# Delta-rule recurrence across chunks: the output fold split by lane, with ScalarE's copies as the source of three lanes

**Profile.** One profiled execution on the slowest core, in us unless ns is written; L12 is line 12 of the kernel. 1 busy time (PEld: TensorE's weight loads), 2 busy tenths in 40 slices (PEclk: granted clock), 3 DMA queues, 4 the chain that ended last, 5 costly groups with the idle time before them and its releaser, 6 DMA issues. The chain is left out here.

```text
span 7230.1 us, 390863 instructions
## 1 busy us (share of the span) xinstructions
PE 5357.1 (74%) x157814; PEld 3932.2 (54%) x157814; DVE 5939.3 (82%) x7972; ACT 2261.3 (31%) x4461; POOL 2610.4 (36%) x1561
## 2 busy tenths in 40 slices
PE   6756666666666666666665688888888888887887
PEld 3344444444444444444443577777777777776664
DVE  6748999999999999999999677777777777777655
ACT  4453334333333333343343111111111111111523
POOL 4312222222222222222221355555555555555001
PEclk9968777777777777777776799999999999999999
DMA  3376666666666666666665577777777777777403
GB/s 97 110 277 197 180 189 197 180 188 191 186 190 195 178 193 182 186 197 181 187 189 151 165 228 226 229 227 228 228 228 229 229 226 229 229 228 215 141 20 104
DMA packets 1515480, 1379.31 MB, mean 191 GB/s; under 512 B 476304, under 2 KB 1243920, under 8 KB 1510704
## 3 DMA queue, kind: packets, MB, share of 16 engines
q1 hardware_dynamic: 1333680, 1209.12, 56.6%
q10 hardware_dynamic: 179200, 161.51, 7.0%
q0 software_dynamic: 2432, 6.89, 0.3%
HBM read 736.19 MB, written 641.01 MB: 190 GB/s over the span
## 5 line engine op out<-in xcount | busy, mean ns | idle before, releaser
L980 POOL TENSOR_TENSOR wc_k_sum<-wc_part_k 128x1024 f32<-128x1024 f32 x256 | 598.3, 2357 | 2666.0 <-DVE wc_part_k L1001 2666.0
L1398 POOL TENSOR_TENSOR ac_state<-ac_state,ac_decay 128x1024 f32<-128x1024 f32 x512 | 990.2, 1934 | 780.6 <-PE ac_p_h L1264 780.4
L1264 PE MATMUL ac_p_h<-ac_state,ac_kq_in 64*64 64x64 f32 x32768 | 730.4, 227 | 392.6 <-DVE ac_rest L1425 302.7
L1360 ACT ACTIVATE ac_u<-ac_p_u 128x256 f32<-128x256 f32 x1024 | 393.5, 384 | 1784.5 <-PE ac_p_u L1281 1623.4
L1420 DVE TENSOR_TENSOR ac_p_h<-ac_p_h,ac_g_in 128x512 f32<-128x512 f32 x1024 | 716.7, 700 | 246.4 <-PE ac_p_h L1264 193.9
L1264 PEld LDWEIGHTS ac_p_h<-ac_state,ac_kq_in 64*64 64x64 f32 x32768 | 617.4, 137 | 505.0 <-issue 504.4
L705 PE MATMUL wc_p_x<-wc_x_q,wc_now_q 128*128 128x256 f32 x1024 | 484.6, 627 | 493.3 <-DVE wc_part_k L1001 492.9
L1059 DVE TENSOR_TENSOR wc_ea<-wc_ea,wc_s_tmp 128x120 f32<-128x120 f32 (+14 forms) x960 | 817.0, 851 | 33.1
L1055 DVE TENSOR_TENSOR wc_s_tmp<-wc_ea 128x120 f32<-128x120 f32 (+14 forms) x960 | 815.0, 849 | 29.8
L1425 DVE TENSOR_TENSOR ac_rest<-ac_p_h,ac_v_in 128x512 f32<-128x512 f32 x1024 | 708.1, 692 | 156.3 <-PE ac_p_o L1309 129.9
L1437 DVE TENSOR_TENSOR ac_state<-ac_state,ac_p_m 128x512 f32<-128x512 f32 x960 | 654.6, 682 | 190.1 <-PE ac_p_m L1296 190.1
(11 more groups left out here) (242 smaller groups left out, 8042.7 us busy)
## 6 DMA issues: line engine op xcount, KB each, us to landing
qd<-wc_kq_t SPq DMA_DIRECT2D x256, 1024.0 KB, 5.8
ac_kq_in<-qd SPq DMA_DIRECT2D x1024, 256.0 KB, 3.9
kd<-wc_k_nat ACTq DMA_DIRECT2D x128, 1024.0 KB, 7.5
ac_k_in<-kd SPq DMA_DIRECT2D x256, 512.0 KB, 4.3
od<-wc_p_form SPq DMA_DIRECT2D x128, 512.0 KB, 3.7
td<-wc_t_form SPq DMA_DIRECT2D x128, 512.0 KB, 6.5
ac_t_in<-td SPq DMA_DIRECT2D x1024, 64.0 KB, 3.3
ac_p_in<-od SPq DMA_DIRECT2D x256, 256.0 KB
```

What stands on the lines that cost most here:

```text
L1264: last = pe.matmul(p_h[2 * C * l:2 * C * l + 2 * C, hi, at:at + DK], kq_in[q][rows, h, lo, :, :].rearrange("p x t -> p (x t)"), state[rows ...
L1398: po.tensor_tensor(part, part, decay[p][:, heads, :].rearrange("p h l -> p l h").unsqueeze(3) .broadcast_to([P, LO, 2 * HQ, DK]), ALU.mult ...
```

**Starting point.**

- time, median of three (lowest to highest): 7223.76 us (7222.84 to 7231.98)
- the profiled execution: 7231.89 us, span 7230.1 us, mean granted clock 0.848
- busy over the span: TensorE 74%, VectorE 82%, ScalarE 31%, GpSimd 36%
- L1309 is the fold; L1425 `rest`, all of its idle time before: 156.3 us, of it 129.9 until the fold's end
- L1264 `read_state`, idle before it: 392.6 us, of it 302.7 until `rest`
- DMA engines busy while the across stage runs: 73% from SyncE's queue

**Reference program.**

```python
def step(S, inp):
    q_t, k_t, v_t, b_g, b_beta = inp
    S = S * jnp.exp(b_g)[..., None, None]
    kv = jnp.einsum('mbhk,mbhkv->mbhv', k_t, S)
    dv = (v_t[None] - kv) * b_beta[..., None]
    S = S + k_t[..., :, None] * dv[..., None, :]
    o_t = jnp.einsum('mbhk,mbhkv->mbhv', q_t, S)
    return (S, o_t)
S0 = jnp.zeros((M, B, H, DK, DV), jnp.float32)
_, ys = jax.lax.scan(step, S0, (qt, kt, vt, gt, bt))
mode_w = jax.nn.softmax(mode_logits, axis=-1)
o = jnp.einsum('tmbhv,hm->bthv', ys, mode_w)
```

**Modification.** The fold is cut by the pair of `hi` and `e` (a lane) into four parts. The first, `read_first`, stands where the whole fold stood, in the first slot. ScalarE copies the other three lanes of each quarter of `rest` to a new buffer `kept`, and `read_kept` folds them from there, half of them at the end of the third slot and half at the end of the fourth. `add_out` stands after `solve(n, 0)` and `update(n - 1, 3)` instead of ahead of them. `rest` waits for the first part and for the copy of its quarter. The copy of the output waits for `folded`, now raised at the end of the fourth slot, and stands a turn later. SyncE's, GpSimd's and all other waits of VectorE are as before.

```diff
@@ -1130,6 +1130,7 @@
         k_s = [sb(f"k_s{h}", [P, CH, DK]) for h in range(2)]
         state = sb("state", [P, LO, H, DK])
         rest = [sb(f"rest{q}", [P, HI, E, HQ, DK]) for q in range(4)]
+        kept = [sb(f"kept{q}", [P, HI * E - 1, HQ * DK]) for q in range(4)]
         u = [sb(f"u{q}", [P, HI, HQ, DK]) for q in range(4)]
         o_out = sb("o_out", [P, 2 * DK])
         p_h, p_m = ps("p_h", [P, HI, 512]), ps("p_m", [P, LO, 512])
@@ -1138,10 +1139,10 @@
         loaded, cleared = sem("loaded"), sem("cleared")
         kq_loaded, t_loaded, p_loaded = four("kq_loaded"), two("t_loaded"), sem("p_loaded")
         k_loaded, g_loaded, decay_loaded, v_loaded = (two(x) for x in ("k_loaded", "g_loaded", "decay_loaded", "v_loaded"))
-        products, scaled, rest_ready, u_done, u_copied = (
-            sem(x) for x in ("products", "scaled", "rest_ready", "u_done", "u_copied"))
-        keys_scaled, updated, added, decayed, folded, out_done, o_copied, o_stored = (
-            sem(x) for x in ("keys_scaled", "updated", "added", "decayed", "folded", "out_done", "o_copied", "o_stored"))
+        products, scaled, rest_ready, rest_kept, u_done, u_copied = (
+            sem(x) for x in ("products", "scaled", "rest_ready", "rest_kept", "u_done", "u_copied"))
+        keys_scaled, updated, added, decayed, folded, first_read, out_done, o_copied, o_stored = (
+            sem(x) for x in ("keys_scaled", "updated", "added", "decayed", "folded", "first_read", "out_done", "o_copied", "o_stored"))
         pe_passed, sp_passed = sem("pe_passed"), sem("sp_passed")
         block = ctx.enter_context(nc.Block())
 
@@ -1299,18 +1300,6 @@
                                              start=True, stop=True, tile_position=(C * lo, DK * hi))
                 last.then_inc(updated, 1)
 
-            def read_out(n):
-
-                wait(rest_ready, n * 4 + 4)
-                wait(o_copied, n)
-                for e in range(E):
-                    for hi in range(HI):
-                        for q in range(4):
-                            last = pe.matmul(p_o[C * q:C * q + C, 0:2 * DK], fold[:, :],
-                                             rest[q][:, hi, e, :, :].rearrange("p h v -> p (h v)"),
-                                             start=hi == 0 and e == 0, stop=False, tile_position=(0, C * q), skip_group_check=True)
-                last.then_inc(folded, 1)
-
             def add_out(n):
                 wait(p_loaded, n * 16 + 16)
                 wait(u_copied, n * 4 + 4)
@@ -1319,36 +1308,64 @@
                         for q in range(4):
                             last = pe.matmul(p_o[C * q:C * q + C, DK * h:DK * h + DK],
                                              p_in[:, q * CQ + h * HI + hi, :], u[q][:, hi, h, :],
-                                             start=False, stop=hi == HI - 1,
+                                             start=False, stop=False,
                                              tile_position=(0, C * q), skip_group_check=True)
                 last.then_inc(out_done, 1)
 
-            def turn(n, first):
+            def read_first(n):
+
+                wait(rest_ready, n * 4 + 4)
+                wait(o_copied, n)
+                for q in range(4):
+                    last = pe.matmul(p_o[C * q:C * q + C, 0:2 * DK], fold[:, :],
+                                     rest[q][:, 0, 0, :, :].rearrange("p h v -> p (h v)"),
+                                     start=True, stop=False, tile_position=(0, C * q), skip_group_check=True)
+                last.then_inc(first_read, 1)
+
+            def read_kept(n, part, quarters):
+
+                if part == 0:
+                    wait(rest_kept, n * 4 + 8)
+                end = part == HI * E - 2
+                for q in quarters:
+                    last = pe.matmul(p_o[C * q:C * q + C, 0:2 * DK], fold[:, :], kept[q][:, part, :],
+                                     start=False, stop=end, tile_position=(0, C * q), skip_group_check=True)
+                if end:
+                    last.then_inc(folded, 1)
+
+            def turn(n, first=False):
                 before = None if first else n - 1
                 read_state(n, 0, first)
                 if not first:
-                    read_out(before)
+                    read_first(before)
                     solve(before, 3)
                     update(before, 2)
                 read_state(n, 1, first)
-                if not first:
-                    add_out(before)
                 solve(n, 0)
                 if not first:
                     update(before, 3)
+                    add_out(before)
                 read_state(n, 2, first)
                 solve(n, 1)
                 update(n, 0)
+                if not first:
+                    read_kept(before, 0, range(4))
+                    read_kept(before, 1, range(2))
                 read_state(n, 3, first)
                 solve(n, 2)
                 update(n, 1)
+                if not first:
+                    read_kept(before, 1, range(2, 4))
+                    read_kept(before, 2, range(4))
 
             turn(0, True)
             with pe.Fori(1, TURNS) as n:
-                turn(n, False)
-            read_out(TURNS - 1)
+                turn(n)
+            read_first(TURNS - 1)
             solve(TURNS - 1, 3)
             add_out(TURNS - 1)
+            for part in range(HI * E - 1):
+                read_kept(TURNS - 1, part, range(4))
 
         @block.scalar
         def _(act):
@@ -1359,19 +1376,41 @@
                     act.wait_ge(out_done, n)
                 act.activation(u[q][:, :, :, :].rearrange("p i h v -> p (i h v)"), p_u[:, 0:HI * HQ * DK], ACT.Copy).then_inc(u_copied, 1)
 
+            def keep(n, q):
+                act.wait_ge(rest_ready, n * 4 + (q + 1))
+                act.wait_ge(folded, n)
+                act.activation(kept[q][:, :, :].rearrange("p y x -> p (y x)"),
+                               rest[q][:, :, :, :, :].rearrange("p i e h v -> p (i e h v)")[:, HQ * DK:], ACT.Copy).then_inc(rest_kept, 1)
+
             def copy_o(n):
-                act.wait_ge(out_done, n + 1)
+                act.wait_ge(folded, n + 1)
                 act.wait_ge(o_stored, n * 16)
                 act.activation(o_out[:, :], p_o[:, 0:2 * DK], ACT.Copy).then_inc(o_copied, 1)
                 act.wait_ge(o_copied, n + 1)
                 act.dma_start(s["oo"][bass.ds(n, 1)].rearrange("o p c -> p (o c)"), o_out[:, :]).then_inc(o_stored, 16)
 
+            def turn(n, first=False, second=False):
+                if not first:
+                    if not second:
+                        copy_o(n - 2)
+                    keep(n - 1, 0)
+                    keep(n - 1, 1)
+                    copy_u(n - 1, 3, second)
+                    keep(n - 1, 2)
+                    keep(n - 1, 3)
+                for q in range(3):
+                    copy_u(n, q, first)
+
+            act.sem_inc(rest_kept, 4)
+            turn(0, True)
+            turn(1, second=True)
+            turn(2)
+            with act.Fori(3, TURNS) as n:
+                turn(n)
+            copy_o(TURNS - 2)
             for q in range(4):
-                copy_u(0, q, True)
-            with act.Fori(1, TURNS) as n:
-                copy_o(n - 1)
-                for q in range(4):
-                    copy_u(n, q)
+                keep(TURNS - 1, q)
+            copy_u(TURNS - 1, 3)
             copy_o(TURNS - 1)
             act.wait_ge(o_stored, 16 * TURNS)
 
@@ -1420,7 +1459,8 @@
                 ve.tensor_tensor(by_row, by_row, per_row.unsqueeze(3).broadcast_to([P, HI, E * HQ, DK]), ALU.mult).then_inc(scaled, 1)
                 ve.wait_ge(scaled, n * 4 + (q + 1))
                 if q == 0:
-                    ve.wait_ge(folded, n)
+                    ve.wait_ge(first_read, n)
+                ve.wait_ge(rest_kept, n * 4 + (q + 1))
                 v = v_in[p][:, q * HQ:q * HQ + HQ, :].rearrange("p h v -> p (h v)").unsqueeze(1)
                 ve.tensor_tensor(rest[q][:, :, :, :, :].rearrange("p i e h v -> p i e (h v)"),
                                  read.rearrange("p i (e x) -> p i e x", e=E),
```

**Outcome.** Run time went up by 4.8%.

| | before | changed |
|---|---|---|
| time, median | 7224.85 us (4 runs) | 7581.19 us (4 runs, 7546.27 to 7594.79) |
| profiled execution | 7231.89 us | 7594.79 us |
| mean granted clock of its span | 0.848 | 0.801 |

The changed kernel is slower: ratio 1.0481, 95% interval 1.0463 to 1.0499, or 356 us. The forecast was 7340 us (7255 to 7405).

A forecast was written before the change was run, and what follows sets the result against it. A loop from product through SyncE's queue and t_in to the next solve was to bound turns: 10.49 us against 9.96, 0.5 us longer in 256 turns, some 120 us over 7223.8; expected 7340 us, 7255 to 7405 in 8 of 10.

The forecast's parts named there:

- The direction and the mechanism: Across stage: p_in's load waits for the later product, closing a loop through t_in to the next solve; slower 0.80.
- The sum of the loop: Solve, update, product, SyncE's issues to t_in, second transfer and landing: 10.49 us against a turn of 9.96 us.
- The last term: End of the loop: second transfer of t_in's pair 0.56 us later, then landing 3.2 us.
- The base: Turn before the change: 9.96 us between v_in's first issues of two turns, a mean turn rather 10.05 us.
- the clock was put at nothing: TensorE's granted clock: the prediction's loop sum and its other side contain no term for it.
- The other side: Loop no longer than the slots, if issues behind p_in follow faster or t_in lands well below 3 us; faster 0.14.
- The strongest alternative: VectorE's wait for the fold saved: 7223.8 - 129.9 = 7094 us, some 7130 with late copies; faster 0.14.
- ScalarE's first copy late: ScalarE's four copies fit its idle time, but the first may come 0.2 us late for `rest[0]`; some 7130 us.
- the fold's gain: First slot: three quarters of the 1.08 us fold moved out, winning about VectorE's 129.9 us wait, but disappearing in the loop.
- ScalarE's delays: ScalarE's first copy perhaps 0.2 us late for `rest[0]`; claimed to disappear in the loop.

**Why the prediction was right in direction and wrong in size.**

**The main cause of the outcome.** The kernel became 356 us slower (7581.19 against 7224.85 us) because the values' product was moved behind `solve(n, 0)` and `update(n-1, 3)`. SyncE's load of p_in waits for that product, and all further loads of the turn stand behind it in the one queue, t_in's first half among them, which the next turn's `solve(n+1, 0)` needs. With the product alone put back, all else as changed, the kernel took 7110.56 us; with the product alone moved in the kernel before, 7378.55 us; with the changed order of TensorE but p_in's load issued behind four kinds of other loads, 7287.82 us. Against the kernel before, the loss has two halves. One is the loop itself. The other is that TensorE, which now waits in the loop, was granted a lower clock: 0.85 of full speed instead of 0.98 in the middle of the stage. With 1.08 us of matmuls whose result nobody uses put into the wait, the clock was 1.00 and the changed kernel took 7403.71 us, 177 us less with more work, and 177 us more than before. The loop's half has the split fold's gain of 116 us already taken off: against the kernel with the product put back, at the same clock of 1.00, it is 293 us.

**The direction and the mechanism: right.** The prediction said that a loop from the product over SyncE's queue and t_in back to the solve would close and set the turn. The trace shows SyncE waiting for the product 228 times, 401.7 us, in 2700 us of the across stage, where before it was 4 times, 1.7 us, in 2400 us.

**The sum of the loop: close, a little short.** It was put at 10.49 us: 2.14 for solve, update, product and the step to p_in's issue, 4.59 from there to t_in's issue, 3.76 for the second transfer of the pair and its landing. In a turn at full clock the changed kernel has 1.99, 4.42 and 4.40, together 10.81 us. The last term was too small: the prediction counted the median landing of 3.2 us from the start of the second issue, while the solve started 4.40 us after the start of the first and 3.50 us after the end of both (5005.22 + 0.90). How much of the difference is this load's own landing is not shown; landings there ran from 2.7 to 4.3 us. With the clock held at 1.00 by filling the wait, the mean turn was 10.93 us.

**The base: wrong in the other direction.** The mean turn before was taken as 10.05 us, a figure that no row gives, beside a single turn of 9.96 us; counted over 1000 us it is 10.25 us. The predicted loop over the predicted base is 0.44 us, 113 us in 256 turns; over the counted base it is (10.49 - 10.25) x 256 = 61 us. At a clock of 1.00 the loop gave 10.93 - 10.25 = 0.68 us, 174 us in 256 turns. So two errors stand against each other: a loop sized 0.44 us too short and a base 0.20 us too short. That 7403.71 us, the time with the clock held up, just falls into the stated range is luck in part.

**The step that failed: the clock was put at nothing.** The prediction took every duration of TensorE from rows at the high clock and gave a lower clock no term and no rival, while it forecast a loop through a transfer that this very engine waits for. The changed kernel had places where the state's read of 0.69 us took 1.13 us. Its turns were 11.68 us long, those of the kernel with the wait filled 10.93 us: 0.75 us in a turn, or 177 us by the two times, half of the loss over the kernel before. Without it the time is 7403.71 us; with it, 7581.19 us, outside the stated 7255 to 7405 us. The Trainium skill, TensorE: Matmul & The Clock Gate, Part 1, says that the low level is the default and that activity releases it, and that there are two levels, 1.2 and 2.4 GHz. The trace agrees in this: adding work to the wait took the granted clock from 0.85 to 1.00. What is not settled is why the product's move alone, with waits for t_in in more turns (171 against 112) but none over 1.3 us, kept 0.96, while the changed kernel, with waits up to 2.3 us, fell to 0.85. The changed kernel's trace points to the longer single waits: between 4400 and 6400 us, of the 40 idle times under 1.0 us that the timeline shows just before a solve, 5 were followed within 5 us by a state's read that took over 0.9 us; of 47 from 1.0 to 1.5 us, 27; of 32 from 1.5 us up, 28. That is a coincidence in time and not a test; no run changed the length of the waits alone, and the kernel before had 25 such slow reads in 778 (the changed one 165 in 686) with no such wait ahead of its solves.

**The other side: sized well.** The strongest alternative was 7094 us, or some 7130 us with ScalarE's first copy late, if the loop did not bind. With the loop opened by the product's old place the kernel took 7110.56 us, so the split fold and the copies are worth 116 us, against 129.9 us that VectorE had waited for the fold; as the granted clock rose from 0.98 to 1.00 as well, the 116 us are not shown to be that wait alone. The prediction also said that the fold's gain and ScalarE's delays would disappear in the loop. At a high clock that nearly holds: 7403.71 us with both and the wait filled, 7378.55 us with the product moved and neither. In the changed kernel itself it does not: beside the late product, the split fold and the copies cost 203 us (7581.19 - 7378.55), most of it by the clock.

**What to carry to other kernels.**

Before moving an operation to a later place on its engine, list who waits for its semaphore, and follow the queue behind that waiter: one load held up holds up all the loads behind it, and here a wait that had come to 1.7 us in 2400 us of the stage became part of a loop of 10.8 us. Take the turn's length for such a comparison from a count over many turns, not from one. When a change makes TensorE wait in each turn, price its work at the lower clock too: here that doubled the loss, and 16 matmuls without a use in each wait took half of it back, though opening the loop (7110.56 us) was worth far more than filling the wait (7403.71 us).

**What the runs showed of the hardware.**

Adding work made the kernel faster: 16 matmuls of 128 columns, put where TensorE waited in each of 255 turns, brought 7581.19 us down to 7403.71 us, while the granted clock rose from 0.85 to 1.00 in the 1000 us looked at.

The same 16 matmuls (32 records in the trace, 128 rows in, 32 rows out, 128 columns) took 3.68 us when all wrote the same group of 32 output rows, and 1.08 us when they went round four groups: 0.115 and 0.034 us for each record. The Trainium skill, TensorEngine Tiling (Array Packing), Key Properties, says that tiles work independently and can run matmuls in parallel; the factor of 3.4 here agrees.
